# A graph layer and eight experts on one core: a bin's 128-row transfers of x and of output made of 94 and 34 rows

**Profiler page.** How to read it: one execution, slowest core, us unless ns; L and a number is a source line. 1 busy time by engine, 2 the same in 40 slices (tenths; PEclk the granted TensorE clock), 3 DMA queues, 4 the chain that set the end, 5 groups by cost and what they waited for, 6 DMA issues and landing times.

```text
span 1476.4 us, 26272 instructions
## 1 busy us (share of the span) xinstructions
PE 1200.9 (81%) x8259; PEld 819.1 (55%) x8259; DVE 1215.3 (82%) x3444; ACT 911.0 (62%) x1735; POOL 871.3 (59%) x928
## 2 busy tenths in 40 slices
PE   0036445646788988999999999999999999999996
PEld 0025334425566655656666666666666666666665
DVE  7999999886678787878988888888888889887664
ACT  6984980034557554655657566665756666576777
POOL 1241480277777777777777777777777777652000
PEclk9977666767999999999999999999999999999999
DMA  8611130053334344343433434343343434322000
GB/s 239 191 56 31 50 125 0 26 167 105 113 114 124 106 116 121 104 132 105 135 106 114 127 105 136 105 135 106 105 135 104 135 106 124 102 83 66 1 19 16
DMA packets 82573, 150.87 MB, mean 102 GB/s; under 512 B 17191, under 2 KB 55370, under 8 KB 82436
## 3 DMA queue, kind: packets, MB, share of 16 engines
q0 software_dynamic: 39840, 108.84, 25.6%
q1 hardware_dynamic: 42596, 40.36, 8.6%
HBM read 129.87 MB, written 19.27 MB: 101 GB/s over the span
## 4 chain that ended last, share of the span: by engine, by line
PE 58%; DVE 20%; POOL 7%; issue 5%; ACT 5%; DMA 4%; DVEq 1%; ACTq 0%; SPq 0%
PE PA L1368 13%; PE PB L1384 13%; POOL gbuf L481 7%; DVE zz L727 5%; DVE zz L728 5%; PE PL L1402 5%; PE PT L1402 4%; PE PN L1402 4%; PE PT L1317 3%; DMA gbuf<-xn_hilo,dsti 3%; DVE acc L977 2%; ACT junk L552 2%; PE PN L1296 2%; PE PT L1296 2%; PE PN L1297 2%
## 5 line engine op out<-in xcount | busy, mean ns | idle before, releaser
L481 POOL DMA_INDIRECT gbuf<-xn_hilo,dsti x830 | 790.8, 953 | 333.8 <-issue 231.4
L1368 PE MATMUL PA<-yT,wsplit 128*128 128x512 f16 (+3 forms) x1440 | 293.7, 344 | 2.5 <-DVE h L1061 2.5
L1384 PE MATMUL PB<-h,wsplit 128*128 128x512 f16 (+3 forms) x1440 | 293.3, 342 | 0.0
L635 ACT ACTIVATE h<-PB,bnt,bns 128x512 f16<-128x512 f32 (+3 forms) x240 | 168.1, 701 | 194.0 <-PE PB L1384 193.3
L624 ACT ACTIVATE h<-PA,bnt,bns 128x512 f16<-128x512 f32 (+3 forms) x240 | 167.3, 697 | 159.9 <-PE PA L1368 159.5
L1061 DVE TENSOR_TENSOR h<-PA,h 128x512 f16<-128x512 f32 (+3 forms) x240 | 140.5, 587 | 61.3 <-ACT PA L625 60.4
L1368 PEld LDWEIGHTS PA<-yT,wsplit 128*128 128x128 f16 x1440 | 134.2, 99 | 93.6 <-issue 3.1
L1067 DVE TENSOR_TENSOR h<-PB,h 128x512 f16<-128x512 f32 (+3 forms) x240 | 140.3, 587 | 54.4 <-ACT PB L636 53.5
L1384 PEld LDWEIGHTS PB<-h,wsplit 128*128 128x128 f16 x1440 | 134.9, 99 | 89.1 <-issue 1.9
L907 DVE TENSOR_SCALAR onehot<-iota_row,srel 128x128 f16<-128x128 f16 x830 | 181.9, 274 | 0.0
L636 ACT ACTIVATE PB<-PB,bnt,bns 128x512 f32<-128x512 f32 (+3 forms) x240 | 160.4, 668 | 0.0
(11 more groups left out here) (233 smaller groups left out, 2005.1 us busy)
## 6 DMA issues: line engine op xcount, KB each, us to landing
gbuf<-xn_hilo,dsti POOLq DMA_INDIRECT x830, 2.8
xn_hilo<-onehot SPq DMA_DIRECT2D x49, 128.0 KB, 1.7
xt<-x_whole_bins SPq DMA_DIRECT2D x49, 128.0 KB
out<-xt SPq DMA_DIRECT2D x49, 128.0 KB
acc<-in_x SPq DMA_DIRECT2D x4, 1536.0 KB
x_whole_bins<-acc SPq DMA_DIRECT2D x4, 1536.0 KB, 12.2
h<-in_L_ffn_W SPq DMA_DIRECT2D x16, 256.0 KB, 2.7
h<-in_L_ffn_Wo SPq DMA_DIRECT2D x8, 256.0 KB, 3.9
```

The lines of the kernel that those rows point to most:

```text
L481: pool.indirect_dma_start(gbuf[:, k % SLOTS, :], None, xn_dram, bass.IndirectOffsetOnAxis(dsti[:, k:k + 1], 0)).then_inc(gat[k % SLOTS], 16)
L635: nc.scalar.activation(h2[:, e % 2, 0, h, 0:w], PB[:, h, 0:w], ACT.Relu, bias=sh, scale=sc)
L1368: last = T_.matmul(PA[:, h, 0:w], wsp[0][:, e, k, wp, h * P:(h + 1) * P], yT[:, g % 2, yp, k, 0:w], start=n == 0, stop=n == 5)
L1384: last = T_.matmul(PB[:, h, 0:w], wsp[1][:, e, k, wp, h * P:(h + 1) * P], h1[:, e % 2, yp, k, 0:w], start=n == 0, stop=n == 5)
```

**Starting point.**

- median of 3 runs: 1480.47 us (1480.09 to 1480.92)
- the profiled execution: 1478.44 us
- its span: 1476.4 us
- TensorE busy: 1200.9 us, 81% of the span
- VectorE busy: 1215.3 us, 82%
- ScalarE busy: 911.0 us, 62%
- GpSimd busy: 871.3 us, 59%
- DMA: the gathers' queue: 39840 packets, 108.84 MB, 25.6% of 16 engines' span
- DMA: the queue of SyncE's transfers: 42596 packets, 40.36 MB, 8.6%
- gathers: 830, median 2.8 us from issue to landing
- chain that ended last: PE 58%, DVE 20%, POOL 7%, issue 5%, ACT 5%, DMA 4%

**Computes.**

```python
def gnn(x, edge_row, edge_col, W1, b1, W2, b2):
    agg = jax.ops.segment_sum(x[edge_col], edge_row, num_segments=6250)
    h = agg + x
    return (h @ W1 + b1) @ W2 + b2

def ffn(x, ...):                              # 8 experts, all of them for each node
    w = softmax(mean(x, axis=0) @ Wr + br)
    h = relu(_bn(einsum('bfd,edh->bfeh', x, W1) + b1, g1, be1, m1, v1))
    h = relu(_bn(einsum('bfeh,ehk->bfek', h, W2) + b2, g2, be2, m2, v2))
    y = einsum('bfeh,ehd->bfed', h, Wo) + bo
    return einsum('bfed,fe->bfd', y, w)

x = x + gnn(_layernorm(x), src, dst, ...)
x = x + ffn(_layernorm(x)[None], ...)[0]
```

**Change tried.** Each of SyncE's loads of a bin into `xt`, and each of its stores of a bin to the output, becomes two transfers: rows 0 to 93 and rows 94 to 127. Only the last group's store (one bin) stays one transfer of 128 rows. The counts that the waits ask for follow. No other transfer and no other engine's work is edited.

```diff
+ROWS = [(0, 94), (94, 34)]
...
         def loads_upto(g):
 
-            return 16 * sum(GS[i] for i in range(g % 2, g + 1, 2))
+            return 16 * len(ROWS) * sum(GS[i] for i in range(g % 2, g + 1, 2))
+
+        def stores_upto(g):
+
+            return loads_upto(g) - (16 * (len(ROWS) - 1) * GS[g] if g == G - 1 else 0)
...
                 for i in range(GS[g]):
-                    sp.dma_start(xt[:, g % 2, i, :], x_dram[bass.ds(b[i] * P, P), :]).then_inc(s[f"xt_in{g % 2}"], 16)
+                    for r, n in ROWS:
+                        sp.dma_start(xt[r:r + n, g % 2, i, :], x_dram[bass.ds(b[i] * P + r, n), :]).then_inc(
+                            s[f"xt_in{g % 2}"], 16)
...
                 for i in range(GS[g]):
-                    sp.dma_start(out[bass.ds(b[i] * P, P), :], xt[:, g % 2, i, :]).then_inc(s[f"out{g % 2}"], 16)
+                    for r, n in (ROWS if g < G - 1 else [(0, P)]):
+                        sp.dma_start(out[bass.ds(b[i] * P + r, n), :], xt[r:r + n, g % 2, i, :]).then_inc(
+                            s[f"out{g % 2}"], 16)
...
                 if g + 2 < G:
-                    sp.wait_ge(s[f"out{g % 2}"], loads_upto(g))
+                    sp.wait_ge(s[f"out{g % 2}"], stores_upto(g))
                     load_x(g + 2)
             for g in (G - 2, G - 1):
-                sp.wait_ge(s[f"out{g % 2}"], loads_upto(g))
+                sp.wait_ge(s[f"out{g % 2}"], stores_upto(g))
```

**Predicted.** It took TensorE, VectorE and, up to about 350 us, GpSimd's gathers to set the pace, with SyncE waiting. Its terms, 0 + 0 + 1 us of contention, gave a forecast of 1481.3 us, range 1478.5 to 1488.

**Effect.** Run time went up by 0.53%.

The changed kernel takes 1487.44 us (median; 1484.76 to 1489.98), the kernel before took 1479.94 us beside it: a ratio of 1.0053, 95% interval 1.0043 to 1.0063, so 7.5 us slower. The profiled execution took 1486.35 us, its span is 1483.1 us against 1476.4 us.

The account below looks back on a forecast made before the run.

Parts of the forecast that it names:

- the side risk: Whole kernel: slower by over 0.2%, chance 0.26, by few DMA engines carrying most of a transfer and gathers landing late.
- the likeliest case: Whole kernel: time within 0.2% of before, chance 0.66, predicted at 1481.3 us.
- The sum itself: Whole kernel: 0 + 0 + 1 us added, the 1 us being contention beside the gathers.
- the case given a chance of 0.26: Whole kernel: slower by over 0.2%, chance 0.26.
- 97 more issues are 34 us of SyncE's idle queue, off the path.: SyncE's queue: 97 more issues at 0.355 us, 34 us over 15 groups, none of it on the path.
- The loads have 17 us of room.: Last load, issued at 1405.8 us, used by VectorE's residual addition at 1422.9 us: 17 us of room, the tightest late case.
- the worst case: SyncE's waits for stores to land: even a doubling of the longest, 4.1 us, fits the last load's room.
- the forecast's own terms: Last load's room: 17 us against 1.4 us store issues, 0.4 us second part, and a doubling of the 4.1 us wait.
- The tail stays, its store being whole.: Kernel's end: the last store, issued at 1474.2 us, stays whole, so the tail stays as it was.
- Contention is one or two gather waits, about 1 us.: TensorE's waits for gathers beside more, uneven packets: one or two more of 0.66 us each, about 1 us.
- The opposite case: 13 loads and 14 split stores: few engines, late gathers, 27 waits of 0.66 us, 18 us, 1498 us; slower side's chance 0.26.

**Why the prediction was right about the side risk and wrong about the likeliest case.**

**The outcome.** The likeliest case was no change, 1481.3 us; the kernel takes 1487.4 us, 7.5 us (0.53%) more than before. That is inside the range of 1478.5 to 1488, near its end, and was the case given a chance of 0.26. (The sum itself, 0 + 0 + 1 us on 1480.47, gives 1481.5, not 1481.3.)

**The main cause.** A transfer of 94 or 34 rows runs on two DMA engines, one of 128 rows on sixteen: each engine closes its share of a transfer with one packet, and the packets of SyncE's queue fell by exactly the 1164 that this implies. With 96 and 32 rows, which give as many transfers and closing packets of 16 engines each, the kernel took 1477.94 us against 1478.21 us before: the whole loss was gone. With only the stores split it was all there (time 1.0076 times that before), so the stores' two engines are enough for all of it. What the split loads cost by themselves was not measured. In the traces the two engines cost time in two ways. A gather lands late at the fourth group's store: 2.4 of the 6.7 us between the profiled executions. And VectorE's register loads are slow behind later stores: 3.7 us. The first way is shown by a run that took it away, the second is in part argued.

**"97 more issues are 34 us of SyncE's idle queue, off the path."** Right: the run with 96 and 32 rows made all of them at no cost. But the price of 0.355 us an issue was wrong for 94 and 34 rows. Issues took up to 3.3 us, and a four-bin store took 17.6 us from its first issue to the load behind it, not 6.0.

**"The loads have 17 us of room."** VectorE waited for no load of x, so the conclusion held, with less left over than forecast. SyncE's longest wait for a store did double, to 8.1 us, as the worst case allowed. But the last load was issued 6.6 us before its use (1423.0 and 1429.6 us), where the forecast's own terms would have left about 11 us. The four-bin loads in the middle lost most of their room too: from their last issue to the addition that needs them there were 757.7 - 730.15 = 27.6 us before and 9.4 us after. When SyncE was made to wait between the bins of a store, about 6 us more, VectorE waited 37.2 us for these loads and the kernel took 1502.6 us.

**"The tail stays, its store being whole."** Right: from the store at 1335 us to the end it took 148.11 us, before 148.08 us.

**"Contention is one or two gather waits, about 1 us."** This is the term that was mis-sized. It was priced by the mean of many waits, 0.66 us, and not by what a gather loses when its data must pass two crowded engines. The gather at the fourth group's store (the group whose store begins at about 633 us) landed 6.4 us after its issue instead of 4.0 us, and the stretch from that store to the next took 2.4 us more. With only the stores split the gather took 7.1 us and the stretch 4.6 us more, 1.7 us of it because TensorE's granted clock fell: after the wait 18 matmuls took 4.28 us instead of 2.60 us, with the clock at 0.66 on average from 640 to 645 us, most of that stretch at 1.2 instead of 2.4 GHz. With that one store put back whole the gather landed in 4.4 us, the stretch took 89.3 us instead of 93.8 us, and the kernel 1484.3 us (1.0040 times the time before, instead of 1.0076). That the two engines carry part of every gather, and so make it late, is an inference; no view here shows single engines.

**The opposite case: few engines, late gathers, 27 waits of 0.66 us, 1498 us.** Its mechanism was half of the truth; its number of places was wrong. It wanted a wait at every load and store, but all 35.4 us of TensorE's waits for gathers lie before 636 us, 34.5 us of them from 350 us on. So the premise that the gathers set the pace only up to about 350 us was wrong as well: they do until about 635 us, and the fourth group's store falls on the last of that stretch. After it TensorE sets the pace and the gathers run ahead. In the three groups before it a late gather cost nothing that stayed: the kernel was 0.8 us late at its first store and 0.6 us late at its fourth, the gathers being the slower side that catches up.

**What the prediction did not have at all: VectorE's register loads.** For every fifth pair of entries VectorE loads ten bin offsets into registers. That takes 1.07 us, and up to 1.7 us before. Behind a split store, while SyncE's issues are stuck, it took up to 4.2 us. Of the seven groups between the stores at 725 and 1335 us, the four with a load over 3.3 us were 0.8 to 1.0 us longer, the other three 0.0 to 0.1 us: 3.7 of the 6.7 us. Over the profiles of four kernels with split stores, 14 groups with such a load were 1.32 us longer on average and 14 without 0.12 us. The longest, 4.27 us behind a load of 5.2 us, again holds a fall of TensorE's granted clock, to 0.50 for 2.7 us, after it had waited 2.66 us for VectorE. When SyncE waited between bins, with the loads of x whole, no register load took over 2.6 us and the time fell from 1.0076 to 1.0038 times that before; with the fourth store whole as well it was 1.0018, 1481.0 us. This part is less firm than the gathers' part. With the fourth store whole, the wait between bins took the seven groups in the profile from 7.5 to 2.1 us over those before the change. With the fourth store split it did not: they were 3.5 us longer without the wait and 3.4 us with it. A store stretched to over 17 us meets more register loads, of which two of about 2.5 us went with 1.2 us each. The link is argued from the groups' lengths and the times; no run removed the slow loads and nothing else.

**What stays open.** The last 0.18%, what split loads of x cost alone, and why a register load by VectorE is slow while SyncE's issue is stuck. The traces show that the two coincide (a store issue of 2.6 us from 903.2 us, the register load of 4.2 us from 903.7 us), not what they share.

**What to carry to other kernels.**

Before a transfer's rows are cut, look at what their number divides by: 128 rows cut at 96 cost nothing here, cut at 94 they cost 0.53%. The check is in the profile's DMA section: packets of SyncE's queue beyond the rows that it moves were 16 for each whole transfer and 2 for each of 94 or 34 rows. And a transfer that is off the critical path by tens of microseconds can still cost time through what it slows beside it: look for the places where TensorE waits for gathers, and for small register loads in the queues of other engines. And look at the granted clock behind a wait of several us: the wait can cost more than its own length.

**What the runs showed of the hardware that was not expected.**

- SyncE's issue of a transfer is not a fixed price: the medians were 0.30 to 0.36 us, the longest 3.3 us when two engines have to take all rows; with sixteen it stayed at 1.4 us or less.
- TensorE's clock fell behind single late gathers. With only the stores split it ran four matmuls between 636.6 and 640.2 us, and the next 18 then took 4.28 us instead of 2.60 us (granted clock 0.66 from 640 to 645 us). In the changed kernel, where the gather landed in 6.4 us instead of 7.1 us, the clock stayed at 1.00.
- A register load of ten offsets by VectorE took 1.06 us at the least and up to 5.2 us behind a split store. It holds up the queue: issued two pairs of entries ahead of its use it was not hidden, and made the kernel before 0.29% slower (1481.95 us). The Trainium skill, "DMA: Bandwidth & Descriptors", section "Latency and other measured facts", gives a floor of about 600 ns for such a load; the 1.06 us here for ten registers lie above it.
- Splitting the rows into 96 and 32 made a four-bin store take 729.96 - 722.93 = 7.0 us until the load behind it, 1 us more than whole, against 17.6 us for 94 and 34.
